# Gated cross-attention and experts on 8 cores: the experts' second layer in fp32, and GpSimd splitting the first layer's weights

**Trace summary.** How to read it: one execution, slowest core, us unless ns; L and a number is a source line. 1 busy time by engine, 2 the same in 40 slices (tenths; PEclk the granted TensorE clock), 3 DMA queues, 4 the chain that set the end, 5 groups by cost and what they waited for, 6 DMA issues and landing times.

```text
span 436.1 us, 6314 instructions; the slowest of 8 cores (428.5 to 436.1 us)
## 1 busy us (share of the span) xinstructions
PE 383.0 (88%) x2144; PEld 168.9 (39%) x2144; DVE 326.6 (75%) x783; ACT 192.0 (44%) x265; POOL 302.5 (69%) x166
## 2 busy tenths in 40 slices
PE   0845879999999999999999999996998889888795
PEld 0533233332334233433433332231223223577684
DVE  4852979878686877468876858778778667599996
ACT  4324105345532634452344246353434575676451
POOL 8392018987998797587869887993897582255564
PEclk9995879999999999999999999997999898999999
DMA  6999500424400360213025132403000211000000
GB/s 158 291 191 234 152 0 2 123 97 113 144 2 1 79 180 20 56 37 108 0 61 165 35 83 105 129 0 96 2 0 13 85 49 49 2 0 2 2 15 12
DMA packets 13687, 31.53 MB, mean 72 GB/s; under 512 B 2084, under 2 KB 3374, under 8 KB 13656
## 3 DMA queue, kind: packets, MB, share of 16 engines
q1 hardware_dynamic: 13656, 31.14, 26.8%
HBM read 22.72 MB, written 0.33 MB: 53 GB/s over the span
## 4 chain that ended last, share of the span: by engine, by line
PE 63%; DVE 20%; issue 3%; ACT 3%; DVEq 0%; POOL 0%; ACTq 0%
PE op L781 21%; PE st L758 10%; PE pa L734 10%; PE st L763 9%; DVE arena L1214 5%; PE mp L687 3%; DVE arena L1124 2%; DVE pm L1048 2%; PE mp L797 2%; DVE junk L1045 2%; DVE X L1233 2%; PE mp L688 2%; PE mp L689 2%; PE mp L808 1%; DVE st L1070 1%
## 5 line engine op out<-in xcount | busy, mean ns | idle before, releaser
L437 POOL TENSOR_TENSOR esum<-esum,E 128x1024 f32<-128x1024 f32 (+1 forms) x83 | 196.2, 2364 | 31.6 <-ACT E L554 24.4
L554 ACT ACTIVATE E<-st 128x1024 f32<-128x1024 f32 (+1 forms) x104 | 106.4, 1023 | 174.4 <-PE st L763 93.0
L781 PE MATMUL op<-E,V 128*64 128x512 f32 (+1 forms) x416 | 113.4, 629 | 0.0
L758 PE MATMUL st<-Q,K 66*128 66x512 f16 (+1 forms) x208 | 78.4, 388 | 8.4 <-ACT E L554 8.4
L1048 DVE TENSOR_REDUCE pm<-pa 128x1 f32<-128x481 f32 x112 | 70.4, 652 | 18.5 <-PE pa L734 18.2
L763 PE MATMUL st<-Q,K 128*128 128x512 f16 (+1 forms) x208 | 79.0, 386 | 0.0
L734 PE MATMUL pa<-K,Q 65*128 65x320 f16 x224 | 76.2, 341 | 0.6 <-issue 0.3
L1045 DVE CUSTOM_DVE_ANT_0 junk<-pa,WB 128x320 f32<-128x320 f32 x112 | 54.2, 490 | 19.5 <-PE pa L734 14.3
L1070 DVE SCALAR_TENSOR_TENSOR st<-WB,anyb,st 128x512 f32<-128x512 f32 (+1 forms) x48 | 47.9, 1016 | 12.1 <-PE st L758 9.6
L734 PEld LDWEIGHTS pa<-K,Q 65*128 65x128 f16 x224 | 21.8, 98 | 68.1 <-DVE pm L1045 37.3
L493 POOL TENSOR_TENSOR arena<-arena 128x320 f16<-128x320 f32 x32 | 29.9, 936 | 23.7 <-DVE arena L1214 22.2
(11 more groups left out here) (163 smaller groups left out, 562.2 us busy)
## 6 DMA issues: line engine op xcount, KB each, us to landing
WB<-bias_rel SPq DMA_DIRECT2D x8, 1536.0 KB, 8.8
K<-arena SPq DMA_DIRECT2D x24, 200.1 KB, 4.7
stage<-in_w SPq DMA_DIRECT2D x8, 512.0 KB, 4.3
Q<-arena SPq DMA_DIRECT2D x24, 128.0 KB, 2.4
arena<-in_ctxT SPq DMA_DIRECT2D x2, 512.0 KB, 9.5
arena<-in_rope_k SPq DMA_DIRECT2D x2, 512.0 KB, 9.0
stage<-in_wq SPq DMA_DIRECT2D x2, 512.0 KB, 12.1
arena<-in_ctxT SPq DMA_DIRECT2D x2, 288.5 KB, 11.6
```

What stands on the lines that cost most here:

```text
L437: pool.tensor_tensor(acc[0:r], acc[0:r], E[0:r, n % ERING, :], ALU.add).then_inc(s["sum_up"], 1)
L554: act.activation(E[0:r, n % ERING, :], stp[n % 2][0:r, :], ACT.Exp).then_inc(s["e_up"], 1)
L758: last = pe.matmul(o, K1[0:XROW + 1, g, k], Q1[0:XROW + 1, g, cols], start=first, stop=not first)
L781: last = pe.matmul(op[hf * D:hf * D + D, :], V[0:r, b, t, g * D:(g + 1) * D], E[0:r, n % ERING, hf * 512:hf * 512 + 512], start=(t == 0), ...
```

**Old kernel.**

| | before |
|---|---|
| median of 3 runs | 439.16 us (438.05 to 476.22) |
| profiled execution, its own time | 437.9 us |
| its span on the slowest core | 436.1 us (cores: 428.5 to 436.1) |
| busy: PE / DVE / ACT / POOL | 383.0 / 326.6 / 192.0 / 302.5 us |
| granted TensorE clock, mean of a core | 0.945 to 0.961 |
| chain that ended last | PE 63%, DVE 20%, issue 3%, ACT 3% |

**Reference program.**

```python
# x (16,256,128), ctx (16,1601,128); 16 query heads, 4 key/value heads, D=64; 8 experts, hidden 512, top 2
x = x + tanh(g_xattn) * attention(layernorm(x), ctx, Wq, Wk, Wv, Wo, rel_pos_bias, mask)
t = layernorm(x)
probs = softmax(t @ gate_w.T);  top_w, top_i = top_k(probs, 2);  top_w /= sum(top_w) + 1e-9
h = gelu(einsum('td,ndh->tnh', t, w1) + b1)           # first layer of every expert
out_all = einsum('tnh,nhd->tnd', h, w2) + b2          # second layer
x = x + tanh(g_ffn) * (take(out_all, top_i) * top_w).sum(1)
```

**Modification.** The second layer's weights are loaded once, 2 MB in fp32, straight to their place after unit 5, and are neither scaled nor split. `down(n)` makes 8 fp32 matmuls of 128x128 in place of 24 in fp16. The hidden activations stay in fp32 with four buffers in place of two, and nothing splits them. The first layer's weights still come through the stage: ScalarE scales each expert's half chunk in place and rounds it in a second instruction, and GpSimd makes the low part, six of them in units 6 and 7 and two in the first two jobs.

```diff
-W_AFTER = {4: (0, 1), 5: (2, 3), 6: (4, 5, 6, 7)}
-W_STEPS = {(u, 10 + i): ((2 * (u - 5) + i, 0), (2 * (u - 5) + i, 1)) for u in (5, 6) for i in range(2)}
-W_STEPS.update({(7, 4 + i): ((4 + i // 2, i % 2),) for i in range(4)})
-W_LATE = {(7, 8 + i): (6 + i // 2, i % 2) for i in range(4)}
-W_JOBS = {i: (6 + i // 2, i % 2) for i in range(4)}
+W_AFTER = {4: (0, 1), 6: (2,), 7: (3,)}
+W2_AFTER = 5
+W_STEPS = {(6, 3): 0, (6, 8): 1, (7, 1): 2, (7, 4): 3, (7, 8): 4, (7, 10): 5}
+W_JOBS = {0: 6, 1: 7}
...
+        W2 = arena[:, NW:2 * NW]
+        HBUF = 4
+        hid = [arena[:, 2 * NW + i * JC:2 * NW + (i + 1) * JC] for i in range(HBUF)]
...
+            def weights_down():            # SyncE, after unit 5; waits for the arena's last readers
...
+                for i in range(4):
+                    c = slice(i * NW // 4, (i + 1) * NW // 4)
+                    sp.dma_start(W2[:, c], w2[:, c]).then_inc(s["w2_in"], 16)
...
+            def chunk_low(e):              # GpSimd
+                c = slice(e * HID, (e + 1) * HID)
+                pool.wait_ge(s["w_hi"], e + 1)
+                pool.tensor_tensor(W1l[:, c], stage[:, e // 2 % 2, e % 2 * HID:(e % 2 + 1) * HID], W1h[:, c], ALU.subtract)\
+                    .then_inc(s["w_lo"], 1)
...
             for n in range(NJOBS):
-                if n >= 2:
-                    pool.wait_ge(s["down_ps"], n - 1)
-                for a in range(2):
-                    c = slice(a * JH, a * JH + LOW_CUT)
-                    pool.wait_ge(s["hid_hi"], 2 * n + a + 1)
-                    pool.tensor_tensor(hid_l[n % 2][:, c], hid[n % 2][:, c], hid_h[n % 2][:, c], ALU.subtract)\
-                        .then_inc(s["hid_lo_pool"], 1)
+                if n in W_JOBS:
+                    chunk_low(W_JOBS[n])
...
+            def chunk_high(e):             # ScalarE
...
+                w = stage[:, e // 2 % 2, e % 2 * HID:(e % 2 + 1) * HID]
+                act.activation(w, w, ACT.Copy, scale=SW).then_inc(s["w_up"], 1)
+                act.wait_ge(s["w_up"], e + 1)
+                act.activation(W1h[:, e * HID:(e + 1) * HID], w, ACT.Copy).then_inc(s["w_hi"], 1)
...
             def gelu(n):
-                if n >= 2:
-                    act.wait_ge(s["hid_hi"], 2 * (n - 1))
-                    act.wait_ge(s["hid_lo_pool"], 2 * (n - 1))
-                    act.wait_ge(s["hid_lo_dve"], 2 * (n - 1))
+                if n >= HBUF:
+                    act.wait_ge(s["down_ps"], n - HBUF + 1)
...
             def up(n):
+                if n < NE:
+                    pe.wait_ge(s["w_lo"], n + 1)
                 if n == 0:
-                    pe.wait_ge(s["w_lo"], 8)
...
             def down(n):
-                        pe.matmul(o, hh[:, t], W2h[:, w], start=(c == 0), stop=False)
-                        pe.matmul(o, hh[:, t], W2l[:, w], start=False, stop=False)
-                        last = pe.matmul(o, hl[:, t], W2h[:, w], start=False, stop=(c == HC - 1))
+                        last = pe.matmul(bank[bk][:, j * 128:(j + 1) * 128], hid[n % HBUF][:, t], W2[:, w],
+                                         start=(c == 0), stop=(c == HC - 1))
...
             dve: hidden_parts(n) and chunk_low(k, half) are removed; accumulate(n) takes wsel in place of wdown
```

More of the change, by code:

```diff
@@ L178, in flamingo_block @@
         wsel = sb("wsel", [128, TT, NE])
-        wdown = sb("wdown", [128, TT, NE])
         sizes = dict(ctx_f=KP, rtmp=2 * RT * KC, ctx_hl=KP, kr=KP, qr=UC, khp=KP // 2, klp=KP // 2, qhp=UC // 2,
@@ L200, in flamingo_block @@
         rq = part["rq"].rearrange("p (b a m) -> p b a m", b=B, a=2)
-        NW = NE * HID
-        W_h, W_l = (arena[:, i * NW:(i + 1) * NW].bitcast(F16) for i in range(2))
-        W1h, W2h, W1l, W2l = W_h[:, 0:NW], W_h[:, NW:2 * NW], W_l[:, 0:NW], W_l[:, NW:2 * NW]
+        NW = HC * NE * DM
+        W1h, W1l = (arena[:, i * NW // 2:(i + 1) * NW // 2].bitcast(F16) for i in range(2))
+        W2 = arena[:, NW:2 * NW]
         JC = HC * M
[L205 to L209, removed]
+        HBUF = 4
+        hid = [arena[:, 2 * NW + i * JC:2 * NW + (i + 1) * JC] for i in range(HBUF)]
         tail = 2 * NW + 4 * JC
@@ L244, in flamingo_block @@
             st_half st_ps bias_done e_up pv_ps sum_up sum_dve o_sb den_ps rden_up on_up wo_ps y_up
-            w_hi w_lo xtf_up lg_ps lg_up lg_max lg_sub lg_exp iota_up gate_up wsel_up wt_ps wt_sb b2_ps b2_up
-            up_ps gelu_up hid_hi hid_lo_dve hid_lo_pool down_ps acc_up""".split()
+            w_up w_hi w_lo xtf_up lg_ps lg_up lg_max lg_sub lg_exp iota_up gate_up wsel_up wt_ps wt_sb b2_ps b2_up
+            up_ps gelu_up w2_in down_ps acc_up""".split()
         s = {n: sem(n) for n in names}
@@ L322, in weight_chunk @@
                     sp.wait_ge(s["w_lo"], 2 * (k - 1))
-                src = w1[2 * k:2 * k + 2].rearrange("e d h -> d e h") if k < 4 else w2[:, (k - 4) * FC:(k - 3) * FC]
-                dst = stage[:, k % 2, :].rearrange("p (e h) -> p e h", e=2) if k < 4 else stage[:, k % 2, :]
-                sp.dma_start(dst, src).then_inc(w_in[k % 2], 16)
+                sp.dma_start(stage[:, k % 2, :].rearrange("p (e h) -> p e h", e=2), w1[2 * k:2 * k + 2].rearrange("e d h -> d e h"))\
+                  .then_inc(w_in[k % 2], 16)
+            def weights_down():
+                sp.wait_ge(s["v_ps"], VROUNDS * B)
+                sp.wait_ge(s["rope_ps"], ROUNDS * PAIRS)
+                sp.wait_ge(s["k1_in"], 32 * PAIRS)
+                sp.wait_ge(s["k2_in"], 64 * PAIRS)
+                sp.wait_ge(s["q1_in"], 32 * PAIRS)
+                sp.wait_ge(s["q2_in"], 64 * PAIRS)
+                for i in range(4):
+                    c = slice(i * NW // 4, (i + 1) * NW // 4)
+                    sp.dma_start(W2[:, c], w2[:, c]).then_inc(s["w2_in"], 16)
             sp.dma_start(mask_u8, mask).then_inc(s["mask_in"], 16)
@@ L387, in _ @@
                         max_row(u + 1)
+                if u == W2_AFTER:
+                    weights_down()
                 for k in W_AFTER.get(u, ()):
@@ L484, in _ @@
                         normalise(u - 1)
+                    if (u, t) in W_STEPS:
+                        chunk_low(W_STEPS[u, t])
             normalise(UNITS - 1)
             for n in range(NJOBS):
-                if n >= 2:
-                    pool.wait_ge(s["down_ps"], n - 1)
-                for a in range(2):
-                    c = slice(a * JH, a * JH + LOW_CUT)
-                    pool.wait_ge(s["hid_hi"], 2 * n + a + 1)
-                    pool.tensor_tensor(hid_l[n % 2][:, c], hid[n % 2][:, c], hid_h[n % 2][:, c], ALU.subtract)\
-                        .then_inc(s["hid_lo_pool"], 1)
+                if n in W_JOBS:
+                    chunk_low(W_JOBS[n])
         @block.scalar
@@ L584, in gate_exp @@
                 act.activation(pr[:, :, :], lg[:, :, :], ACT.Exp).then_inc(s["lg_exp"], 1)
[L586 to L589, removed]
+            def chunk_high(e):
+                act.wait_ge(w_in[e // 2 % 2], 16 * (e // 4 + 1))
+                if e == 0:
                     act.wait_ge(s["k2_in"], 64 * PAIRS)
@@ L594, in chunk_high @@
                     act.wait_ge(s["q1_in"], 32 * PAIRS)
-                act.activation(W_h[:, k * FC + c0:k * FC + c0 + FC // 2], stage[:, k % 2, c0:c0 + FC // 2], ACT.Copy,
-                               scale=SW).then_inc(s["w_hi"], 1)
+                w = stage[:, e // 2 % 2, e % 2 * HID:(e % 2 + 1) * HID]
+                act.activation(w, w, ACT.Copy, scale=SW).then_inc(s["w_up"], 1)
+                act.wait_ge(s["w_up"], e + 1)
+                act.activation(W1h[:, e * HID:(e + 1) * HID], w, ACT.Copy).then_inc(s["w_hi"], 1)
             def gelu(n):
-                b, e = divmod(n, NE)
-                if n >= 2:
-                    act.wait_ge(s["hid_hi"], 2 * (n - 1))
-                    act.wait_ge(s["hid_lo_pool"], 2 * (n - 1))
-                    act.wait_ge(s["hid_lo_dve"], 2 * (n - 1))
+                e = n % NE
+                if n >= HBUF:
+                    act.wait_ge(s["down_ps"], n - HBUF + 1)
                 for c in range(HC):
@@ L606, in gelu @@
                         act.wait_ge(s["up_ps"], HC * n + c + 2)
-                    act.activation(hid[n % 2][:, c * M:(c + 1) * M], stp[n % 2][:, c * M:(c + 1) * M], ACT.Gelu,
+                    act.activation(hid[n % HBUF][:, c * M:(c + 1) * M], stp[n % 2][:, c * M:(c + 1) * M], ACT.Gelu,
                                    bias=b1_sb[:, e * HC + c:e * HC + c + 1], scale=1.0 / SW).then_inc(s["gelu_up"], 1)
@@ L649, in _ @@
                         values_out(1, V_STEPS[u, t], "mp")
[L650 to L653, removed]
+                    if (u, t) in W_STEPS:
+                        chunk_high(W_STEPS[u, t])
                     if u == FRONT_UNIT:
@@ L664, in _ @@
                 gelu(n)
+                if n in W_JOBS:
+                    chunk_high(W_JOBS[n])
                 if n == 1:
@@ L861, in down @@
                 e, bk = n % NE, f"pa{n % 2}"
```

(26 more changed lines are left out.)

**After the run.** New time over old: 0.973, so faster.

| | before | after |
|---|---|---|
| median | 438.61 us (4 runs) | 427.93 us (4 runs) |
| ratio of after to before | | 0.973, 95% interval 0.969 to 0.977 |
| profiled execution, its own time | 437.9 us | 427.48 us |
| its span on the slowest core | 436.1 us (core 1) | 425.7 us (core 3) |
| median span of a die | 434.8 and 431.6 us | 421.2 and 420.5 us |

The account below looks back on a forecast made before the run. VectorE was taken to pace the expert jobs before, TensorE after. 439.2 + 1.5 (expert jobs) - 4 (attention splits) + 1 (late sums) = 437.7 us; predicted 437.5 us, range 429 to 447.

Parts of the forecast that it names:

- two of them are on the chain, 2.83 and 2.56 us; I credit 4 of these 5.4 us: Attention of the last two units: VectorE's splits leave, two of them on the chain, saving 4 of 5.4 us.
- GpSimd gives about 1 us back through late sums: Attention, last two units: GpSimd takes six splits, an estimated 1.5 us each, and its late sums cost about 1 us.
- gains nothing and loses about 1.5 us: Last stage, 16 expert jobs: TensorE becomes the limit, 1.31 plus 1.95 us a job, and the stage loses about 1.5 us.
- The group that was read for their pace: Output projection: four fp32 matmuls leave eight instructions in 1.13 us, so eight in the second layer take 1.95 us.
- the forecast end, 433: Expert jobs: 54 us from 379.2, so the last matmul ends near 433.
- Early waits for ScalarE, about 1.5 us: Start of the expert jobs: two more weight chunks and table loads on ScalarE cost about 1.5 us.
- The way to a slower kernel: a lower clock in the dense last stage: Expert jobs: gapless TensorE gets a lower clock, a fifth of the stage at half pace, about 449 us; chance of slower 0.11.

**Why the prediction was wrong.**

The forecast was 437.5 us, "within 2%"; the change took the time from 438.61 to 427.93 us, ratio 0.973 (0.969 to 0.977), below the range. The main cause of the gain is that VectorE no longer makes the low parts of the first layer's weights (the splits) at the ends of attention units 5 and 6, which gives 10.6 us. With these eight splits left out of the kernel before, the high part taken in their place and the next loads waiting for ScalarE's rounding instead, it took 427.3 us (ratio 0.976), and the stretches from the denominator of unit 4 to that of unit 5, and from there to that of unit 6, shortened by 6.0 and 4.6 us, as after the change. With the splits given back to VectorE at the places of the new kernel, and nothing else changed, the kernel after took 433.1 us.

- *Attention: "two of them are on the chain, 2.83 and 2.56 us; I credit 4 of these 5.4 us."* This is the step that failed. It counted the lengths of two splits that the chain showed from 333 us on, passed over two more there (1.20 us at 336.54), and had not looked at the end of unit 5, where four more stand. Of its two, the one of 2.56 us lies in unit 7, where the change gave nothing: from the denominator of unit 6 to that of unit 7 it took 24.8 us before and 24.8 to 26.9 after. And it took an instruction's length for its cost. A split of 0.68 us waits up to 2.2 us for a sum of GpSimd, the bias additions of the next unit's scores stand behind four of them, and TensorE pauses for 3.31 us at the end of unit 5 and for 3.44 at the end of unit 6. Behind each pause it is granted the lower of its two levels (0.50 of 2.4 GHz), for some 6 and 3.5 us. An estimate from these: 6.7 us of pauses, and half of 9.5 us of slow clock, is 11.5 us, near the 10.6 that went. The clock's part shows by itself in a run with the same splits cut to 8 of 512 columns: two cores met pauses of 1.02 and 0.97 us, the clock fell to 0.50 on the first and stayed at 1.00 on the second, and the stretch that holds the end of unit 5 took 40.3 us on the first and 35.4 on the second. On seven cores of that run 3.6 of the 10.6 us stayed, so the wait alone, without the splits' own length, is the smaller part. The Trainium skill, "SBUF — State Buffer", section "SBUF: two separate sides", says that VectorE instructions with two operands in SBUF and GpSimd's take a shared pair of ports by exclusive lock, held for a whole instruction. The traces agree: 128x8 took 0.15 us alone and up to 2.37 us beside a sum of 2.36 us, where sharing a bandwidth would have left it far shorter.
- *"GpSimd gives about 1 us back through late sums."* The mechanism was right, the term too small. GpSimd's split of 512 columns took 1.16 us (1.5 had been estimated), but those in unit 7 delay its sums. With GpSimd's splits cut to 8 columns the kernel took 422.55 us, the stretch from the denominator of unit 6 to that of unit 7 fell from a median of 25.5 to 23.1 us, 2.4 us, and the ratio to before went from 0.973 to 0.9653.
- *Expert jobs: "gains nothing and loses about 1.5 us".* They gained 2.6 us (61.3 to 58.7). TensorE did become the limit, at 3.10 us a job. Two sizes were off. The eight fp32 matmuls took 1.79 us, not 1.95. The group that was read for their pace, eight instructions of the output projection, stands behind a pause of 1.15 us, and its first instruction takes 0.19 us until the next starts; all the others are 0.112 us apart, and sixteen at 0.112 are 1.79. Over the jobs that is 16 x 0.16 = 2.6 us. And the forecast end, 433, was set against 431.67, the start of the last job's 24 matmuls, where their end at 433.2 was the like: 1.5 us. Together 4.1 us, from a loss of 1.5 to a gain of 2.6. With the old second layer put back the kernel took 428.13 us and this stage 60.5 to 60.7 us.
- *Early waits for ScalarE, about 1.5 us.* Not tested apart; ScalarE is busy 9.84 of 10 us from 370 to 380 us, with the two late weight chunks and two table loads in that stretch, and TensorE 8.11, so about 1.9 us of idle time is there.
- *The way to a slower kernel: a lower clock in the dense last stage.* It did not happen. TensorE is busy 10.00 of 10 us in four stretches in a row at a granted clock of 1.00. The low clock stood behind pauses, not behind dense work.

What stays open: why the clock fell behind one pause of a microsecond and not behind another as long, and so how the 10.6 us divide between pause and clock beyond the estimate above. That four buffers in place of two bring anything was not tried.

**What to carry to other kernels.**

A short elementwise instruction with two SBUF operands on VectorE costs what GpSimd is doing at that moment, and where TensorE waits behind it, the pause can bring a slow clock that costs more than the pause: 4.9 us behind a pause of 1.02 us on one core here, and no slow clock behind one of 0.97 us on another. So look at the min and max of such a group, not its mean, and at the stretch after each pause of TensorE, before crediting its removal with its length. Moving the work to the engine that would have blocked it removes the wait, at the price of its own queue: where that engine is itself nearly full, as in the last unit here, part comes back. In the last stretch of attention VectorE's splits hardly waited (0.69 us each, 0.78 once), and it was shorter with them (22.6 to 23.9 us) than with GpSimd's (24.8 to 26.9); a kernel with GpSimd's splits in unit 6 and VectorE's in unit 7 was not tried.

**What the hardware showed that was not expected.**

- The same split took 0.68 us with GpSimd idle and up to 2.88 us beside GpSimd's sums; a 128x8 one 0.15 and 2.37 us. The row maxima of 480 columns, read from PSUM, took 0.65 to 0.66 us throughout, with GpSimd adding beside them.
- Also one-operand VectorE instructions between fp32 tiles in SBUF waited: after the change the 128x128 scaling of the tokens took 0.33 to 0.95 us in seven cases, and 2.40 us in the one that started together with a sum of GpSimd (at 337.7 us).
- Eight fp32 matmuls of 128x128x128 are sixteen instructions and took 1.79 us, against about 1.35 us for the 24 fp16 ones that they replace; the 0.44 us more a job is less than VectorE's two casts alone, 0.74 us each, that it saves.
- Work that looked movable into gaps of VectorE (busy 75% of the span) made the kernel 3.05% slower when it was spread over the unit.
